# Two graph layers on one core: layer 1's three edge stages merged into one loop, one-hots stored by the first pass

## The chip, the core and the metric

The kernel runs on one core of a Trainium2 chip. The metric is the time of one execution on the device in microseconds (us). Five engines work side by side and meet through semaphores: PE (TensorE, matmuls), DVE (VectorE), ACT (ScalarE), POOL (GpSimd, which also issues the indirect DMAs) and SP (SyncE, which issues the plain DMAs). Sixteen DMA engines move the data.

## What is computed

3125 nodes with 256 features, 50,000 edges sorted by destination (`dst`), four heads of 64. The destinations are drawn so that low node numbers have many edges. Layer 0 is an attention over edges, summed by `src`; layer 1 one summed by `dst`, with keys, values, queries and 64 edge types. Both end in a layer norm with the layer's input added. Cut to what the change touches:

```python
Q, K, V = (enh @ Wq + bq), (enh @ Wk + bk), (enh @ Wv + bv)      # N x 4 x 64, enh = x + 0.1 * query_emb
mod_k = K[src] + 0.2 * rel_w[edge_relations][:, None, :]
scores = einsum('ehd,ehd->eh', Q[dst], mod_k) / D ** 0.5
seg_max = segment_max(scores, dst)
ex = exp(scores - seg_max[dst])
denom = segment_sum(ex, dst)
w = ex / denom[dst]
agg = segment_sum(w[:, :, None] * V[src], dst)
msgs = where(deg > 0, agg, V)
```

## The kernel before, in words

Nodes lie in 25 windows of 128 (`NW`), edges in 220 groups of 256 (`NG`, `GE`), each group two tiles of 128 edges (`TPG`) whose destinations all lie in one window. A group's rows of a table that is indexed by destination are fetched with a one-hot matrix and a matmul on the window's table; rows indexed by source are gathered by indirect DMA. Buffers are rings of `EL` = 10 slots, the loops run over 22 rounds of 10 groups, and each slot has its own semaphores. Each engine's order of instructions is written out by hand in its block. Stages are separated by a barrier over all engines.

- `prepare` projects the features of layer 0, ranks the edges and finds each group's first edge.
- `layer0_edges` (L501) makes the scores of layer 0. Per group SP loads a record table (L532) and two rows of int16, source lane and destination, broadcast to all partitions (L536); DVE compares them to get two one-hots (L548, L549); PE fetches terms and features with them (L634, L642); ACT copies the features out of PSUM (L662); POOL scatters the 256 rows to DRAM in the order of their source, one indirect DMA per tile (L677). SP may load a slot again when DVE has made the slot's one-hots of the round before (L534).
- `layer0_sum` (L685) loads those rows in order and sums them per source window; `layer0_nodes` (L820) normalises, projects queries, keys and values, keeps the queries in SBUF as three bf16 parts (`table3`) and writes keys, values and both side by side to DRAM (L861 to L866).
- `layer1_scores` (L1032): per group SP loads destination and edge type, broadcast (L1073), DVE makes two one-hots from them (L1133, L1134), PE fetches queries (L1106, six matmuls of 256 columns) and relation vectors (L1112), POOL gathers the keys, and in every second group keys and values together (L1092). DVE adds relation and keys (L1146) and multiplies by the queries (L1151); ACT sums the 64 products of a head, eight times a group (L1181). SP stores the values that came with the keys by slot (L1063).
- `segment_max` (L1187): scores and destinations are transposed so that a tile lies along a row, scanned forwards and backwards with gates at the segments' borders (L1310, L1311), tile borders are joined through a small trip to DRAM and two scans of 448 columns on four partitions (L1326, L1334), and the weights are the exponentials of score less maximum.
- `layer1_sum` (L1356): per group the values are gathered by POOL (L1402, every second group) or loaded by SP (L1388), a one-hot of f32 is made (L1470), the values are multiplied by their weights on ACT, DVE and POOL together (L1437, L1376), PE sums them by destination (L1453, f32) and DVE adds the result to the window's sums (L1492).
- `layer1_nodes` (L1514): division by the weights' sum, projection, two layer norms, output.

## Time and profile before

| | us |
|---|---|
| median of 3 runs | 2357.12 |
| lowest and highest run | 2346.06, 2358.9 |
| span of the profiled execution | 2347.1 |

The profile gives the profiled execution's span, from its first instruction to its last, and no other time of its own; the median of the runs lies 10 us above it.

| engine | busy us of the span | share |
|---|---|---|
| PE | 1717.8 | 73% |
| DVE | 1701.3 | 72% |
| POOL | 1472.0 | 63% |
| ACT | 1264.4 | 54% |

The kernel moves 386 MB, 165 GB/s on average. Since the stages don't overlap, these shares say little: the table of windows, one for each stage, is the view to begin with. A row of it gives for each engine the busy time and the instructions, then the granted TensorE clock (1.00 is 2.4 GHz, 0.50 is 1.2 GHz), the share of time in which the DMA engines were busy, and what they moved in GB/s. In the groups of instructions a line reads: line, engine, operation, output and inputs, count, then busy time in us, mean ns of one, and the idle time of the engine just before them with what ended it. SP's DMA issues are seen in the timeline as SPq.

### The profile page before, as it was taken

The page shows a single profiled execution, that of the slowest core. Times are in us where ns is not written, and L with a number is a line of the kernel's source. Part 1 is how long each engine was busy: PE and PEld are TensorE (multiplying, and loading weights), DVE is VectorE, ACT ScalarE, POOL GpSimd, SP SyncE. Part 2 cuts the span into 40 slices and gives each one's busy share as a digit, 9 for nine tenths or more (in the row PEclk, how much of TensorE's full clock was granted, in tenths as well). Part 3 has the DMA queues.
Part 4 walks back from the last instruction along what each step waited for, and adds up shares of the span by engine and source line. Part 5 has one row for each costly group of instructions (what it writes and reads, how often), then busy time and mean ns, then how long its engine had stood idle before and what let it go on. Part 6 is the DMA issues. An engine that isn't in the chain of part 4 may idle for free. (4 is left out here: it accounts for less than half of the span.)

```text
span 2347.1 us, 56323 instructions
## 1 busy us (share of the span) xinstructions
PE 1717.8 (73%) x8406; PEld 1101.3 (47%) x8407; DVE 1701.3 (72%) x5446; ACT 1264.4 (54%) x7207; POOL 1472.0 (63%) x2042
## 2 busy tenths in 40 slices
PE   7579798888888629996867777767674056666685
PEld 5456565555555426664324444444443034444452
DVE  1994487777777649998536777777776568888757
ACT  3223343333333329994336777787775068778610
POOL 2111477777777759994007777777773078888682
PEclk8778887666676669998985555565555589999955
DMA  3034366555565339993249999998994056666601
GB/s 98 6 108 150 85 170 168 155 155 153 148 150 147 94 115 270 271 268 107 90 136 256 261 264 264 265 259 266 261 254 123 1 164 179 175 178 179 134 12 43
DMA packets 405941, 386.33 MB, mean 165 GB/s; under 512 B 104368, under 2 KB 364974, under 8 KB 405766
## 3 DMA queue, kind: packets, MB, share of 16 engines
q1 hardware_dynamic: 346054, 216.70, 35.6%
q0 software_dynamic: 59840, 169.14, 22.4%
q14 instruction: 34, 0.28, 0.0%
q8 instruction: 13, 0.21, 0.0%
HBM read 271.70 MB, written 120.64 MB: 167 GB/s over the span
## 5 line engine op out<-in xcount | busy, mean ns | idle before, releaser
L677 POOL DMA_INDIRECT rows_by_src<-layer_edges_row,layer_edges_at x440 | 432.7, 983 | 145.7 <-issue 142.8
L1181 ACT ACTIVATE layer_scores_prod<-layer_scores_prod 128x64 f32<-128x64 f32 x1760 | 422.8, 241 | 137.2 <-DVE layer_scores_prod L1151 133.9
L1106 PE MATMUL layer_scores_ps_q<-all_table,layer_scores_hot 128*128 x1320 | 309.8, 404 | 175.3 <-DVE layer_scores_hot_r L1134 174.3
L1092 POOL DMA_INDIRECT layer_scores_key<-keys,layer_scores_at x220 | 208.8, 949 | 205.8 <-DVE layer_scores_at L1138 139.1
L1181 ACT ACTIVATION_READ_ACCUMULATOR layer_scores_prod<-layer_scores_prod (+1 forms) x1760 | 327.9, 186 | 0.0
L634 PE MATMUL layer_edges_ps_a<-all_table,layer_edges_hot 128*128 128x100 bf16 x1320 | 275.2, 358 | 64.9 <-DVE layer_edges_hot L549 62.3
L1453 PE MATMUL layer_sum_ps<-layer_sum_rhs,layer_sum_hot 128*128 128x261 f32 x880 | 228.9, 401 | 122.3 <-POOL layer_sum_rhs L1376 89.2
L1106 PEld LDWEIGHTS layer_scores_ps_q<-all_table,layer_scores_hot 128*128 128x128 bf16 x1320 | 163.0, 125 | 252.7 <-issue 203.6
L642 PE MATMUL layer_edges_ps_f<-all_table,layer_edges_hot 128*128 x1320 | 265.1, 356 | 9.9 <-ACT layer_edges_row L662 9.5
L767 PE MATMUL layer_sum_ps<-layer_sum_rhs,layer_sum_hot 128*128 128x260 f32 x880 | 220.5, 409 | 56.5 <-POOL layer_sum_rhs L735 56.5
L1092 POOL DMA_INDIRECT layer_scores_both<-keys_and_values,layer_scores_at x220 | 208.7, 949 | 67.1 <-issue 66.8
L1402 POOL DMA_INDIRECT layer_sum_vin<-values,layer_sum_at x220 | 215.5, 979 | 54.7 <-issue 53.6
L1453 PEld LDWEIGHTS layer_sum_ps<-layer_sum_rhs,layer_sum_hot 128*128 128x128 f32 x880 | 159.3, 193 | 191.9 <-issue 169.7
L1437 ACT ACTIVATE layer_sum_rhs<-layer_sum_vin,layer_sum_rhs 128x64 f32<-128x64 f32 x880 | 230.6, 333 | 0.0
L634 PEld LDWEIGHTS layer_edges_ps_a<-all_table,layer_edges_hot 128*128 128x128 bf16 x1320 | 149.8, 120 | 160.1 <-DVE layer_edges_terms L580 49.1
L767 PEld LDWEIGHTS layer_sum_ps<-layer_sum_rhs,layer_sum_hot 128*128 128x128 f32 x880 | 151.2, 190 | 125.9 <-issue 56.9
L642 PEld LDWEIGHTS layer_edges_ps_f<-all_table,layer_edges_hot 128*128 128x128 bf16 x1320 | 160.4, 122 | 84.2 <-issue 21.5
L752 ACT ACTIVATE layer_sum_rhs<-layer_sum_rin,layer_sum_rhs 128x64 f32<-128x64 f32 x660 | 178.1, 332 | 0.0
L1151 DVE TENSOR_TENSOR layer_scores_prod<-layer_scores_prod,layer_scores_ps_q 128x512 f32<-128x512 f32 x220 | 151.0, 686 | 7.5
L657 ACT ACTIVATE layer_edges_row<-all_edge 128x2 f32 (+1 forms) x220 | 45.6, 207 | 201.9 <-DMA rows_by_src<-layer_edges_row,layer_edges_at 201.2
L787 DVE TENSOR_SCALAR layer_sum_hot<-all_cols,layer_sum_rin 128x128 f32<-128x128 f32 x440 | 151.2, 383 | 0.0
L662 ACT ACTIVATE layer_edges_row<-layer_edges_ps_f 128x256 f32<-128x256 f32 x440 | 143.4, 382 | 0.0
(281 smaller groups left out, 3295.0 us busy)
## 6 DMA issues: line engine op xcount, KB each, us to landing
layer_sum_rin<-rows_by_src SPq DMA_DIRECT2D x220, 264.0 KB, 3.2
values_by_slot<-layer_scores_both SPq DMA_DIRECT2D x110, 260.0 KB
layer_sum_vin<-values_by_slot SPq DMA_DIRECT2D x110, 260.0 KB
layer_edges_wide<-edge_rows SPq DMA_DIRECT2D x220, 128.0 KB, 3.7
layer_scores_wide<-edge_rows SPq DMA_DIRECT2D x220, 128.0 KB
rows_by_src<-prepare_neutral SPq DMA_DIRECT2D x50, 264.0 KB
rows_by_src<-layer_edges_row,layer_edges_at POOLq DMA_INDIRECT x440
all_edge<-edge_records SPq DMA_DIRECT2D x220, 8.0 KB
```

What stands on the lines that cost most here:

```text
L634: last = nc.tensor.matmul(ps_a[b % 2][:, q, 0:NW * HEADS], hot[:, b, 0, q * P:(q + 1) * P], t.table3[:, :, k * ROWW + HD:k * ROWW + HEADS ...
L642: last = nc.tensor.matmul(ps_f[b % 2][:, q, 0:HEADS * FH], hot[:, b, 1, q * P:(q + 1) * P], feats, start=k == 0, stop=k == 2)
L677: pool.indirect_dma_start(t.rows_dram, bass.IndirectOffsetOnAxis(ap=at[:, b, q:q + 1], axis=0), row[:, b, q, :], None, bounds_check=NROWS - 1,
L752: last = nc.scalar.activation(rhs[:, b, 0, h * HD:(h + 1) * HD], rin[:, b, 0, h * HD:(h + 1) * HD], ACT.Copy, scale=rhs[:, b, 0, D + h:D + ...
L767: last = nc.tensor.matmul(ps[b % BANKS][:, 0:D + HEADS], hot[:, b, q, :], rhs[:, b, q, :], start=q == 0, stop=q == TPG - 1)
L787: last = nc.vector.tensor_scalar(hot[:, b, q, :], t.cols[:, :], rin[:, b, q, D + HEADS:D + HEADS + 1], None, ALU.is_equal)
L1092: pool.indirect_dma_start(gathered(b, q), None, t.key_dram if b % 2 == 0 else t.both_dram, bass.IndirectOffsetOnAxis(ap=at[:, b, q:q + 1], ...
L1106: nc.tensor.matmul(ps_q[b % BANKS][:, q, :], hot[:, b, q * P:(q + 1) * P], t.table3[:, bass.ds(win, 1), k * ROWW:k * ROWW + D].rearrange(" ...
L1181: last = nc.scalar.activation(terms, terms, ACT.Copy, accum_out=t.score[:, bass.ds(g * TPG + q, 1), h])
L1402: pool.indirect_dma_start(vin[:, b, q, :], None, t.val_dram, bass.IndirectOffsetOnAxis(ap=at[:, b // 2, q:q + 1], axis=0)).then_inc(val_in ...
L1437: last = nc.scalar.activation(rhs[:, b, 0, h * HD:(h + 1) * HD], vin[:, b, 0, h * HD:(h + 1) * HD], ACT.Copy, scale=rhs[:, b, 0, D + h:D + ...
L1453: last = nc.tensor.matmul(ps[b % BANKS][:, 0:D + HEADS + 1], hot[:, b, q, :], rhs[:, b, q, :], start=q == 0, stop=q == TPG - 1)
```

## The change

The three edge stages of layer 1 become one, `layer1_edges`, in which each group's keys and values are gathered together, once, into a ring of 20 slots, and the values are multiplied by their weights and summed while later groups are scored. The maximum is taken per batch of ten groups (20 tiles, 80 rows of tile and head): scans over the batch's transposed scores, joined to the running maximum of the segment that straddles the batch's border; the sums of that window are rescaled when the maximum grows. Each engine's loop runs over steps, and a step handles group u in scoring, group u-14 in turning its one-hot, u-15 in scaling, u-16 in summing and u-17 in adding to the window's sums. The one-hots of destination and edge type are made by `layer0_edges`, stored to DRAM (`hot_dram`) and loaded again; the one-hot that the sum needs is made from the stored one by a matmul with the identity and an ACT copy. POOL prepares keys, gates and borders inside `layer0_nodes`. The normed features and the values are stored to DRAM and loaded by `layer1_nodes`. POOL's preparation, some 35 instructions, is not in the diff below, which is cut to its core:

```diff
@@ layer0_edges, SP
                         sp.dma_start(wide[:, b, :, :], t.row_dram[0:2, bass.ds(e0, GE)].partition_broadcast(P)).then_inc(wide_in[b], 16)
+                        for q in range(TPG):
+                            sp.dma_start(wide_type[q * RELS:(q + 1) * RELS, b, :],
+                                         t.row_dram[2, bass.ds(e0 + q * P, P)].partition_broadcast(RELS)).then_inc(wide_in[b], 16)
+                        if not first:
+                            store(r - 1, b)
+                def store(r, b):
+                    sp.dma_start(t.hot_dram[bass.ds(EL * r + b, 1), :, :].rearrange("a p c -> (a p) c"), keep[:, b, :]).then_inc(stored[b], 16)
@@ layer0_edges, DVE, one_hots
-                    dve.wait_ge(wide_in[b], 16 * (r + 1))
+                    dve.wait_ge(wide_in[b], 48 * (r + 1))
                     dve.wait_ge(f_ready[b], r)
-                    nc.vector.tensor_scalar(hot[:, b, 0, :], wide[:, b, 0, :], t.lane[:, 0:1], None, ALU.is_equal)
-                    nc.vector.tensor_scalar(hot[:, b, 1, :], wide[:, b, 1, :], t.win_lane[:, bass.ds(g, 1)], None,
+                    dve.wait_ge(stored[b], 16 * r)
+                    nc.vector.tensor_scalar(keep[:, b, GE:KEEPW], wide_type[:, b, :], t.lane_type[:, 0:1], None, ALU.is_equal)
+                    nc.vector.tensor_scalar(hot[:, b, :], wide[:, b, 0, :], t.lane[:, 0:1], None, ALU.is_equal)
+                    nc.vector.tensor_scalar(keep[:, b, 0:GE], wide[:, b, 1, :], t.win_lane[:, bass.ds(g, 1)], None,
@@ layer0_nodes, SP
-                    sp.dma_start(t.key_dram[bass.ds(c * CW * P, CW * P), :].rearrange("(w p) m -> p w m", p=P), keys[:, :, :]).then_inc(s.k_out, 16)
...
+                    sp.dma_start(t.x_dram[chunk, :].rearrange("(w p) m -> p w m", p=P), t.x[:, bass.ds(c * CW, CW), 0:D]).then_inc(s.x_out, 16)
+                    for w in range(CW):
+                        sp.wait_ge(s.kv_kept, c * CW + w + 1)
+                        sp.wait_ge(s.flagged, c * CW + w + 1)
+                        sp.dma_start(t.kv_dram[bass.ds((c * CW + w) * P, P), :], kv[:, w, :]).then_inc(kv_out[w], 16)
@@ layer1_scores, segment_max and layer1_sum removed, layer1_edges added: SP and POOL
+                for g in range(NG):
+                    r, u = divmod(g, RING)
+                    if r:
+                        pos, count = seen(r, u, RING)
+                        sp.wait_ge(hot_up[pos], count)
+                    sp.dma_start(keep[:, u, :], t.hot_dram[g, :, :]).then_inc(hot_in[u], 16)
...
+                    if r:
+                        pos, count = seen(r, u, RING)
+                        pool.wait_ge(summed[pos], count)
+                    for q in range(TPG):
+                        pool.indirect_dma_start(kv[:, u, q, :], None, t.kv_dram,
+                                                bass.IndirectOffsetOnAxis(ap=t.at[:, g * TPG + q:g * TPG + q + 1], axis=0)).then_inc(kv_in[u], 16)
@@ PE, a step: expand, add_up, turn_hot, then a batch's transposes
+                    pe.wait_ge(hot_in[u], 16 * (r + 1))
+                    if group(r, u, 2) is not None:
+                        before, count2 = seen(r, u, 2)
+                        pe.wait_ge(multiplied[before], count2)
+                    expand_rel(u, 0).then_inc(rel_half[pos], 1)
+                    for q in range(TPG):
+                        for k in range(3):
+                            nc.tensor.matmul(ps_q[u % 2][:, q, :], keep[:, u, q * P:(q + 1) * P],
+                                             t.table3[:, bass.ds(win, 1), k * ROWW:k * ROWW + D].rearrange("p a m -> p (a m)"),
+                                             start=k == 0, stop=k == 2)
+                    pe.wait_ge(rel_half[pos], count)
+                    expand_rel(u, 1).then_inc(expanded[pos], 1)
...
+                    pe.wait_ge(hot_kept[pos], count)
+                    pe.wait_ge(scaled[pos], count)
...
+                    for q in range(TPG):
+                        last = nc.tensor.matmul(ps_a[v % 2][:, 0:SUMW], hot[:, v % 4, q * P:(q + 1) * P], kv[:, v % RING, q, D:FLAG + 1],
+                                                start=q == 0, stop=q == TPG - 1)
...
+                    for q in range(TPG):
+                        last = nc.tensor.matmul(ps_h[:, q * P:(q + 1) * P], keep[:, v, q * P:(q + 1) * P], ident[:, :], start=True, stop=True)
@@ ACT, a step: the one-hot's copy, a batch's gate, carry, factor and exponentials, then the reductions
+                        nc.scalar.activation(hot[:, (u - HOT_LAG) % 4, :], ps_h[:, 0:GE], ACT.Copy).then_inc(hot_kept[pos], 1)
...
+                        act.wait_ge(multiplied[pos], count)
                         for q in range(TPG):
+                            for h in range(HEADS):
+                                terms = kv[:, u, q, h * HD:(h + 1) * HD]
+                                last = nc.scalar.activation(terms, terms, ACT.Copy, accum_out=score[:, u // EL, u % EL * TPG + q, h:h + 1])
@@ DVE, a step
+                        dve.wait_ge(kv_in[u], 16 * TPG * (r + 1))
+                        dve.wait_ge(expanded[pos], count)
+                        tt(by_head(rows), by_head(rows), ps_r[u % 2][:, 0:TPG * HD].rearrange("p (q f) -> p q f", q=TPG).unsqueeze(2)
+                           .broadcast_to([P, TPG, HEADS, HD]), ALU.add).then_inc(with_rel[pos], 1)
+                    if group(r, u, ADD_LAG) is not None:
+                        add_group(r, u)
+                    if scoring:
+                        dve.wait_ge(with_rel[pos], count)
+                        tt(rows, rows, ps_q[u % 2][:, :, :], ALU.mult).then_inc(multiplied[pos], 1)
+                    k = batch(r, u, ENDS_LAG)
+                    if k is not None:
+                        scan_tiles(k)
+                    k = batch(r, u, CARRY_LAG)
+                    if k is not None:
+                        carry_over(k)
+                    k = batch(r, u, MAX_LAG)
+                    if k is not None:
+                        subtract_max(k)
+                    if group(r, u, SCALE_LAG) is not None:
+                        scale(r, u)
@@ DVE, scale
+                    dve.wait_ge(s.weighed, k + 1)
+                    rows = by_head(kv[:, (u - SCALE_LAG) % RING, :, D:FLAG])
+                    tt(rows[:, :, :, 0:HD], rows[:, :, :, 0:HD], rows[:, :, :, HD:VH].broadcast_to([P, TPG, HEADS, HD]), ALU.mult).then_inc(scaled[pos], 1)
@@ layer1_nodes, SP, in each of five chunks; POOL waits for val_in, DVE and POOL for x_in
+                    sp.dma_start(val[:, c * CW:(c + 1) * CW, :], t.kv_dram[chunk, D:FLAG].rearrange("(w p) m -> p w m", p=P)).then_inc(s.val_in, 16)
+                    sp.dma_start(x[:, c * CW:(c + 1) * CW, :], t.x_dram[chunk, :].rearrange("(w p) m -> p w m", p=P)).then_inc(s.x_in, 16)
```

`scan_tiles`, `carry_over` and `subtract_max` are DVE's batch work: two scans of 80 rows by 128 columns; one copy, two scans of 88 columns, and five small ops on one partition, each waiting for the one before; two more scans of 80 by 128 and two combinations. `add_group` adds PSUM to the window's sums (128x261) and, once a batch, first multiplies them by the factor. PE's and ACT's part of a batch are transposes of the scores, of the tiles' ends and of the result, and small copies between them.

## Rows read from the trace of the kernel before

**Rows 1.** Windows, one for each stage shown, and two short ones.
```profile
256.00:841.00 585.00, 480.06 (x2640) 310.24 (x2640) 426.19 (x1783) 211.87 (x1100) 432.72 (x440) 0.71 0.53 143
841.00:1085.00 244.00, 220.50 (x880) 151.17 (x880) 223.41 (x662) 203.02 (x880) 226.49 (x662) 0.95 0.85 244
1085.00:1219.00 134.00, 101.52 (x300) 46.23 (x300) 73.75 (x202) 47.05 (x156) 1.34 (x4) 0.88 0.26 86
1219.00:1795.00 576.00, 398.19 (x2640) 234.55 (x2640) 420.65 (x1327) 438.39 (x3520) 417.51 (x440) 0.55 0.90 257
1795.00:1879.00 84.00, 9.78 (x42) 7.54 (x42) 50.29 (x43) 9.15 (x14) 0.19 (x2) 0.52 0.05 1
1879.00:2225.00 346.00, 228.87 (x880) 159.28 (x880) 276.20 (x990) 264.48 (x1320) 279.89 (x331) 0.96 0.62 170
...
320.00:326.00 6.00, 6.00 (x44) 4.37 (x42) 5.04 (x21) 2.77 (x16) 4.58 (x5) 1.00 0.69 164
1500.00:1506.00 6.00, 4.15 (x26) 2.50 (x27) 3.80 (x12) 4.29 (x36) 4.67 (x5) 0.50 0.98 320
```

**Rows 2.** Groups of instructions by form, POOL's indirect DMAs.
```profile
L677 POOL DMA_INDIRECT rows_by_src<-layer_edges_row,layer_edges_at x440 | 432.7, 983 | 145.7 <-issue 142.8 <-DVE layer_edges_row L591 2.9
...
L1092 POOL DMA_INDIRECT layer_scores_both<-keys_and_values,layer_scores_at x220 | 208.7, 949 | 67.1 <-issue 66.8 <-DMA values_by_slot<-layer_scores_both 0.3
```

**Rows 3.** Waits of all engines from 300 to 800 us: total, times, longest.
```profile
ACT layer_edges_row L657 <- DMA rows_by_src<-layer_edges_row,layer_edges_at: 195.5, 161, 2.9
POOL rows_by_src L677 <- issue: 117.0, 384, 0.3
```

**Rows 4.** Timeline of SP's queue in layer0_edges and layer0_nodes: start, duration.
```profile
607.27 0.38 SPq L532 DMA_DIRECT2D all_edge<-edge_records  x1
607.90 0.38 SPq L536 DMA_DIRECT2D layer_edges_wide<-edge_rows  x1
609.17 0.38 SPq L532 DMA_DIRECT2D all_edge<-edge_records  x1
...
1150.24 0.40 SPq L861 DMA_DIRECT2D keys<-layer_nodes_keys  x1
1150.86 0.39 SPq L862 DMA_DIRECT2D values<-all_val  x1
1151.43 0.94 SPq L865 DMA_DIRECT2D keys_and_values<-layer_nodes_keys  x1
```

**Rows 5.** Timeline of DVE in layer1_sum.
```profile
1962.17 0.43 DVE L1492 TENSOR_TENSOR all_acc<-all_acc,layer_sum_ps 128x261 f32 x1
1962.51 0.48 DVE L1470 TENSOR_SCALAR layer_sum_hot<-all_cols,all_local 128x128 f32<-128x128 f32 x2
```

**Rows 6.** Groups of instructions by form, DVE.
```profile
L1151 DVE TENSOR_TENSOR layer_scores_prod<-layer_scores_prod,layer_scores_ps_q 128x512 f32<-128x512 f32 x220 | 151.0, 686 | 7.5
...
L1492 DVE TENSOR_TENSOR all_acc<-all_acc,layer_sum_ps 128x261 f32 x220 | 93.6, 425 | 50.4 <-PE layer_sum_ps L1453 35.2 <-issue 12.0
...
L1376 DVE TENSOR_TENSOR layer_sum_rhs<-layer_sum_vin,layer_sum_rhs 128x256 f32<-128x256 f32 x110 | 54.2, 492 | 8.9 <-ACT layer_sum_rhs L1431 8.9
...
L1310 DVE TENSOR_TENSOR_SCAN all_acc<-all_acc,segment_max_val 128x1792 f32<-128x1792 f32 x1 | 3.9, 3892 | 0.0
...
L570 DVE SCALAR_TENSOR_TENSOR layer_edges_at_f<-all_edge,all_trash,all_valid x100 | 22.3, 223 | 17.1 <-DVE all_valid L567 16.4 <-issue 0.7
```

**Rows 7.** Timeline of PE in layer0_edges, layer1_scores and layer1_sum.
```profile
320.08 0.86 PE L642 MATMUL layer_edges_ps_f<-all_table,layer_edges_hot 128*128 x6
...
1499.99 1.46 PE L1106 MATMUL layer_scores_ps_q<-all_table,layer_scores_hot 128*128 x6 [0.43 <-DVE layer_scores_hot_r L1134]
...
1962.42 2.00 PE L1453 MATMUL layer_sum_ps<-layer_sum_rhs,layer_sum_hot 128*128 128x261 f32 x8 [1.09 <-POOL layer_sum_rhs L1376]
```

**Rows 8.** Groups of instructions by form, POOL in layer1_nodes.
```profile
L1619 POOL TENSOR_TENSOR layer_nodes_shifted<-all_x,layer_nodes_beta 128x1280 f32 x4 | 11.9, 2973 | 0.0
```

**Rows 9.** The page's list of DMA issues: KB each, us to landing.
```profile
layer_sum_rin<-rows_by_src SPq DMA_DIRECT2D x220, 264.0 KB, 3.2
```

More of the change, by code:

```diff
@@ L539, in _ @@
                     turn(r, False)
+                for b in range(EL):
+                    sp.wait_ge(hot_made[b], NG // EL)
+                    store(NG // EL - 1, b)
+                for b in range(EL):
+                    sp.wait_ge(stored[b], 16 * (NG // EL))
             @block.vector
@@ L844, in layer0_nodes @@
         qres = sb("qres", [P, CW, D], F32)
-        keys = sb("keys", [P, CW, D], F32)
+        kv = sb("kv", [P, CW, KVW], F32)
+        ends = sb("ends", [1, NT], F32)
+        whole = sb("whole", [1, NT], F32)
+        joined = sb("joined", [1, NT + 1], F32)
+        begins = sb("begins", [1, NB], F32)
+        begins_all = sb("begins_all", [P, NB], F32)
+        turned_keys = t.edge[:, :, :].rearrange("p n c -> p (n c)")[0:ROWS, 0:NB * P].rearrange("p (b e) -> p b e", e=P)
         ps_x = [psum(f"ps_x{b}", [P, 512]) for b in range(4)]
@@ new lines, in _ @@
+                step_done(ts(begins[:, :], begins[:, :], float(NO_KEY), None, ALU.add))
+                step_done(pool.partition_broadcast(begins_all[:, :], begins[:, :]))
+                step_done(tt(t.straddles[:, :], t.win_lane[:, 0::EL], begins_all[:, :], ALU.subtract))
+                ts(t.straddles[:, :], t.straddles[:, :], 0.0, float(HD) ** -0.5, ALU.is_equal, ALU.mult)
+                step_done(pool.memset(t.tile_gate[:, :, :, :, :], -BIG))
+                flags(2)
+                for d in range(2):
+                    step_done(tt(ends[:, :], whole[:, :], joined[:, d:NT + d], ALU.mult))
+                    step_done(ts(ends[:, :], ends[:, :], 1.0, BIG, ALU.subtract, ALU.mult))
+                    by_tile = ends[:, :].rearrange("p (b n) -> p b n", n=TB)
+                    if d == 1:
+                        by_tile = by_tile[:, :, ::-1]
+                    step_done(copy(t.tile_gate[:, :, d, :, 1:TB + 1], by_tile.unsqueeze(2).broadcast_to([1, NB, HEADS, TB])))
@@ L881, in _ @@
+                for c in range(3, CH):
+                    flags(c)
             @block.vector
             def _(dve):
-                dve.wait_ge(s.pad_zero, 3)
+                dve.wait_ge(s.pad_zero, 2)
                 def norm(c):
@@ new lines, with seen, group, batch @@
+HOT_LAG, SCALE_LAG, SUM_LAG, ADD_LAG = 14, 15, 16, 17
+GATE_LAG, ENDS_LAG, CARRY_LAG, MAX_LAG, WEIGH_LAG = 8, 11, 12, 13, 14
+def seen(r, u, lag=0):
+    v = u - lag
+    return v % EVENTS, RING // EVENTS * r + v // EVENTS + 1
+def group(r, u, lag=0):
+    g = RING * r + u - lag
+    return g if not isinstance(g, int) or 0 <= g < NG else None
+def batch(r, u, lag):
+    if (u - lag) % EL:
+        return None
+    k = 2 * r + (u - lag) // EL
+    return k if not isinstance(k, int) or 0 <= k < NB else None
@@ L1094, in _ @@
[L1094 removed]
+                for g in range(NG):
+                    r, u = divmod(g, RING)
+                    if r:
[4 more added lines that the diff above has]
+                                                bass.IndirectOffsetOnAxis(ap=t.at[:, g * TPG + q:g * TPG + q + 1], axis=0)).then_inc(kv_in[u], 16)
@@ L1115, in _, with expand_rel @@
-                rounds(pe, NG // EL, turn)
+                pe.wait_ge(s.set, 3)
+                pe.wait_ge(s.ident_set, 1)
+                def expand_rel(u, q):
+                    half = slice(q * RELS, (q + 1) * RELS)
+                    for k in range(3):
+                        last = nc.tensor.matmul(ps_r[u % 2][:, q * HD:(q + 1) * HD], keep[half, u, GE:KEEPW], rel3[half, k, :],
+                                                start=k == 0, stop=k == 2)
+                    return last
@@ new lines, in add_up @@
+                def add_up(r, u):
+                    pos, count = seen(r, u, SUM_LAG)
+                    v = u - SUM_LAG
+                    pe.wait_ge(hot_kept[pos], count)
+                    pe.wait_ge(scaled[pos], count)
+                    if group(r, u, SUM_LAG + 2) is not None:
+                        before, count2 = seen(r, u, SUM_LAG + 2)
+                        pe.wait_ge(kept[before], count2)
+                    for q in range(TPG):
+                        last = nc.tensor.matmul(ps_a[v % 2][:, 0:SUMW], hot[:, v % 4, q * P:(q + 1) * P], kv[:, v % RING, q, D:FLAG + 1],
+                                                start=q == 0, stop=q == TPG - 1)
+                    last.then_inc(summed[pos], 1)
@@ new lines, in turn_hot @@
+                def turn_hot(r, u):
+                    pos, count = seen(r, u, HOT_LAG)
+                    v = (u - HOT_LAG) % RING
+                    if group(r, u, HOT_LAG + 1) is not None:
+                        before, count2 = seen(r, u, HOT_LAG + 1)
+                        pe.wait_ge(hot_kept[before], count2)
+                    for q in range(TPG):
+                        last = nc.tensor.matmul(ps_h[:, q * P:(q + 1) * P], keep[:, v, q * P:(q + 1) * P], ident[:, :], start=True, stop=True)
+                    last.then_inc(hot_up[pos], 1)
```

800 lines of the change are left out of this document (342 added, 458 removed).

## The prediction

> **What bounds the kernel now.** I read the windows by stage first [rows 1]. The kernel runs eight stages one after the other, six of them shown, with a barrier between them, so a stage's length is its own. Layer 1's edges take three of them: scores (1219 to 1795 us), segment maximum (1795 to 1879) and sum (1879 to 2225), 1006 us together. With 220 groups of 256 edges the scores stage takes 2.6 us a group and the sum stage 1.57 us. In the scores stage the DMA engines are busy for 0.90 of the time, while no compute engine passes 0.76; POOL issues two gathers a group, 0.95 us each [rows 2]. In the maximum stage nearly everything stands still: 84 us with 50 us of DVE in it.
>
> The first pass (layer0_edges, 256 to 841 us) is the other stage that the change touches. Its waits show POOL idle almost only for "issue", 384 gaps of 0.30 us, while ACT waits 195.5 us for scatters to free a slot [rows 3]. One scatter keeps POOL busy for 983 ns [rows 2], so two of them take 2 x (0.98 + 0.30) = 2.57 us a group, 565 us for 220: **POOL's issue of scatters is the bound there**. DVE has 426 us of work in 585, ACT 212, the DMA engines are at 0.53 [rows 1]. The engine that the page doesn't count as busy, SP, is the one to watch [rows 4]: where it runs without waiting it issues a record load, 0.63 us later the row load, and 1.27 us later the next record load (a register load from memory and its checks lie in between): 1.90 us a group, of which 0.38 us each are the two DMA issues.
>
> **The change, part by part.**
>
> *First pass, SP.* Each group now issues three DMAs more: two loads of 64 partitions (edge types) and one store of the one-hots. All are dynamic, so each costs its 0.38 us and the register work around it. The nearest rows are three back-to-back dynamic stores of the node stage, which start 0.62 and 0.57 us apart [rows 4]; I take 0.58. SP then needs 1.90 + 3 x 0.58 = 3.64 us a group, more than POOL's 2.57. The store is issued behind the loads of the next round, the loads behind the wait for the slot's last one-hot ten groups back, so nothing hides SP's serial time. 220 x 3.64 = 801 us, and about 11 us from the last load to the last scatter: 812 in place of 585, **+227 us**. Lower bound: if the added issues cost no more than their 0.38 us, 3.04 us a group, +95; below that, nothing, if the engine takes them up beside the work that I count (a rival). Upper bound: 0.63 each, 3.79 us, +260.
>
> The other additions of this pass lie under that: one compare of 128 columns on DVE, 0.24 us (two take 0.48 [rows 5]), against 2.57 - 1.94 = 0.6 us of room now; 130 KB more traffic a group, a third of what the DMA engines move, at 0.53 busy. DVE's new wait (the store of the slot's last one-hots) has ten groups of lead; the PE matmuls and the scatters queue behind it, but it is SP's pace that they feel.
>
> *Layer 1 in one loop.* Per group of 256 edges, by engine:
>
> DVE. The addition of the relation is one op of 128x512 in place of two of 256, and the product with the queries is the same 128x512 as now: 0.69 us each [rows 6]. Adding the sums: 0.43 [rows 6]. Scaling the values moves wholly onto DVE, 128x512: no row has it. Twice the 256-column row, 492 ns, is 0.98; the 512-column row with one operand in PSUM is 0.69 [rows 6]. That 492 is measured beside POOL's multiplications, which are gone, so I take 0.75. Together 2.56. Successive ops start before the one ahead has ended: an addition of 0.43 us is followed after 0.34 [rows 5], so four times 0.08 come off: 2.24. The one-hot compares, two of 128 columns in the sum and two of 256 in the scores, are gone.
>
> Every ten groups DVE also does six scans, some small ops and a rescaling. A scan of 1792 columns takes 3.89 us [rows 6], 2.17 ns a column; with 0.15 fixed (an op of 4 columns takes 0.22 in all [rows 6]) four of 128 columns are 1.7 us, two of 88 columns 0.7. Two combinations of 128 columns 0.6, two moves of 160 columns 0.6, three of a few columns 0.5, the rescaling 0.43: 4.5 us. About nine of these wait for the one before; a dependent small op sits idle for 0.17 us [rows 6]: 1.5. That is 0.60 us a group; for the round trips through PE and ACT I add 0.26. **DVE needs 3.1 us a group.**
>
> POOL issues two gathers of 2080-byte rows a group. Its scatters of 1056-byte rows take 983 ns and its gathers of 2064-byte rows 949 [rows 2], so the size doesn't show: with the 0.30 us gap 2 x 1.25 = 2.5 us, under DVE. They wait for the sums of twenty groups back, which leaves some four groups, 12 us, of lead. DMA traffic falls from 656 KB to 630 KB a group (532 gathered, 98 of stored one-hots), in 3.1 us instead of 2.6, so 0.90 busy becomes about 0.75.
>
> ACT: eight reductions as now, 438 us in 220 groups [rows 1], 2.0 us; one PSUM copy of 128x256, at most half of the 0.96 us that two such and three small ops take it in a group of the first pass [rows 1]; 0.1 of batch work: 2.6 us. Under DVE, with less room than it looks: the reductions of a group start only when its product is made.
>
> PE keeps all its matmuls and adds two narrow ones that turn the one-hot. At the full clock (2.4 GHz, granted 1.00) six matmuls of 264 columns take 0.86 us and eight f32 records of the sum 2.00, so 1.0 for a group's four [rows 7]; with 0.3 for the relations and 0.2 for the turns, 2.4 us. At 1.2 GHz (granted 0.50) the six take 1.46 us [rows 1, 7]; with the rest nearly doubled likewise, 4.3. The clock is therefore a rival below.
>
> The loop: the first 17 groups, in which nothing is summed yet, go at POOL's 2.5 us, 43 us; 203 x 3.1 = 629; the last 17 steps, without scoring but with the last batch's chain laid bare, about 40; for stretches at the low clock 15. 727 us in place of 1006: **-279 us**. The loads of the relation table and the first gathers overlap, as now.
>
> *Small terms.* POOL's preparation of gates and keys in the node stage handles some 20,000 columns; at the 2.3 ns a column of its addition of 1280 [rows 8] that is 46 us, in a stage of 134 in which POOL does 1.3 [rows 1]. ACT's and PE's first steps queue behind its first five ops, about 10 us, which pass while DVE normalises the first chunk: nothing; without that cover, 10. Six smaller stores a chunk take the place of four and move fewer bytes: -2. In the last stage POOL's first product now waits for 650 KB of values; a load of 264 KB lands 3.2 us after its issue [rows 9], so some 7 us on the chain that ends the kernel: +7.
>
> **The sum.** 2347 + 227 - 279 + 5 = 2300 us of span. The page gives the span alone; the median of the runs, 2357, lies 10 us above it, so 2310 us.
>
> **Where a rule and the rows part.** The Trainium skill, "DMA: Bandwidth & Descriptors", section "Issuing engines are not separate DMA queues", says that issuing from several engines only saves the sequencer's time to start a DMA, "usually small relative to the DMA itself". By that rule the three added issues weigh little, the first pass stays at POOL's pace and the kernel would come to about 2090 us; the SP rows above, 0.57 to 0.62 us from issue to issue, speak against it. The Trainium skill, "VectorE: DVE Perf Modes", section "The TRN2 errata", gives (N + 151) / 0.96 ns for an f32 tensor_tensor, 0.69 us at 512 columns; with that for the scaling the loop would take 12 us less. No row here shows that op alone.
>
> **Rivals.**
> 1. *SP keeps up.* The first pass stays at 2.57 us a group and only the merged loop counts: 2310 - 227 + 8 = 2090. For it: SP's added DMAs are small. Against: they are serial on one queue, and the 1.90 us have no idle in them. A milder form, 3.0 to 3.3 us, gives 2170 to 2235. 15%.
> 2. *PE at the low clock (ends slower).* The scores stage ran at 0.55 of the clock, layer0_edges at 0.71, both sum stages at 0.95 and 0.96 [rows 1]. The merged loop has the matmuls of both kinds. If PE, at 4.3 us a group when low, is low half of the time, the loop's period is (3.1 + 4.3) / 2 = 3.7 and the loop 844 us: about 2430. For it: expansion of the next group queues on PE behind the sum, which waits for DVE's last op of the step before. Against: low, PE would be busy without a pause, and the stage in which it is busiest, 220 of 244 us, has 0.95. The point of change is a period of 3.35 us: above it the whole is slower than before. 17%.
> 3. *DVE dearer than counted.* Scaling at 0.98 and 0.2 us more of waiting each group: 3.5 us, +80: 2390, slower. 13%.
> 4. *Gathers bind.* If DVE needs less than 2.5 us, the loop goes at POOL's pace, about 600 us: 2185. It needs DVE without its batch work. 5%.
> That leaves 50% for the forecast, which with its own bounds (SP 3.5 to 3.75, loop 3.0 to 3.3) spans 2265 to 2350.
>
> **The numbers.** A difference of 0.5%, 12 us, is about what runs of this kernel can tell from none. Nearly all of the forecast and all of rivals 1 and 4 are faster: 0.62. Rivals 2 and 3 are slower but for their mild ends: 0.28. 0.10 lies within 0.5%. The range reaches from the milder form of rival 1 to rival 2: 2195 to 2435.
>
> **What the changed profile would show.** SP's issues in the first pass without a gap, five in 3.6 us, POOL and ACT there waiting for DVE and DVE for the row loads; if POOL still has only its 0.30 us gaps, step one is wrong. In the merged loop DVE above 0.9 busy and 3.1 us from step to step, PE's clock above 0.9, gathers landed before they are wanted; if PE is busy throughout at a clock of 0.7, or DVE waits for ps_r, rival 2 is at work. The stages should last some 812 and 727 us. What would break the forecast is either of these two being off by 60 us alone.

## The result and the profile after

The changed kernel takes 2488.41 us (median; 2479.6 to 2489.94), the kernel before 2354.93 us in the same comparison: a ratio of 1.055, 95% interval 1.052 to 1.057. It is slower by 133 us where 47 us faster was forecast, and outside the range. The profiled execution has a span of 2477.8 us beside 2347.1.

The windows by stage of the changed kernel (first pass, layer 0 sum, layer0_nodes, merged loop, layer1_nodes; columns as in [rows 1]):

```profile
259.50:1178.30 918.80, 565.37 (x2640) 324.84 (x2640) 461.08 (x2003) 207.12 (x1100) 429.10 (x440) 0.50 0.50 122
1178.30:1424.00 245.70, 219.93 (x880) 151.32 (x880) 227.70 (x663) 202.99 (x880) 227.41 (x665) 0.95 0.84 243
1424.00:1582.30 158.30, 106.48 (x324) 50.51 (x324) 90.07 (x202) 51.00 (x164) 50.79 (x55) 0.83 0.19 69
1582.30:2347.20 764.90, 621.54 (x4180) 425.77 (x4180) 592.18 (x1197) 521.80 (x3829) 451.57 (x440) 0.87 0.67 182
2347.20:2477.80 130.60, 83.78 (x200) 47.03 (x200) 83.69 (x232) 12.74 (x36) 64.47 (x80) 0.54 0.25 79
```

One border of [rows 1] was 10 us off. The first thing that belongs to the scores stage of the kernel before is this DMA, in the timeline of SP's queue:

```profile
1228.68 0.58 SPq L1059 DMA_DIRECT2D layer_scores_rel<-in_L_gnn_rel_w  x1
```

so layer0_nodes ended there and not at 1219, and layer 1's edges took 997 us, not 1006. With that:

| stage | before | after | difference | forecast |
|---|---|---|---|---|
| first pass (layer0_edges) | 585 | 919 | +334 | +227 |
| layer0_nodes | 141 | 158 | +17 | -2 |
| layer 1's edges | 997 | 765 | -232 | -279 |
| layer1_nodes | 121 | 131 | +9 | +7 |
| preparation, layer 0 sum | 503 | 505 | +2 | 0 |

Of the 178 us of miss 107 are the first pass's, 47 the loop's and 19 the node stage's. In the first pass the compute engines have little more to do than before (DVE 461 us instead of 426, ACT 207 instead of 212; PE's 2640 matmuls take 565 instead of 480, at a granted clock of 0.50 instead of 0.71) in a stage half as long again. None of them is busy for more than 0.62 of it, so the bound is to be sought in what isn't counted as busy. SP's queue there:

```profile
500.24 0.40 SPq L544 DMA_DIRECT2D layer_edge<-edge_records  x1
500.89 0.38 SPq L548 DMA_DIRECT2D layer_edges_wide<-edge_rows  x1
501.46 1.21 SPq L550 DMA_DIRECT2D layer_edges_wide_type<-edge_rows  x2
502.89 0.40 SPq L556 DMA_DIRECT2D one_hots<-layer_edges_keep  x1
504.20 0.40 SPq L544 DMA_DIRECT2D layer_edge<-edge_records  x1
```

Five issues in 3.96 us, against two in 1.90 in [rows 4]. The two type loads take 1.43 us from the first's start to the store's. SP's own waits in the first pass are a view of their own. The kernel before has one row there, and the changed kernel, from 300 to 1100 us, has none: its SP waits for nobody.

```profile
SPq L530 <- DVEq L573: 76.9, 66, 2.7
```

The waits of all engines from 300 to 1100 us (total, times, longest):

```profile
ACT layer_edges_terms L683 <- DVEq L601: 597.0, 97, 7.5
DVE layer_edges_keep L575 <- DMA one_hots<-layer_edges_keep: 327.9, 184, 3.6
POOL rows_by_src L705 <- DVE layer_edges_row L619: 317.2, 130, 4.3
PE layer_edges_ps_a L662 <- DVE layer_edges_keep L577: 302.9, 193, 3.0
...
POOL rows_by_src L705 <- issue: 106.7, 258, 1.9
```

Every engine waits for DVE, and DVE by this list for the stored one-hots. The list alone thus names another suspect than SP's issues: the landing of a store. The first experiments have to tell the two apart.

### The profile page after: what moved, and what is told of

The parts are those of the page before. It is cut to its first block and busy times, and to the rows that moved or that the text cites. A ratio compares the mean times of both kernels' runs of the same rounds, so it can differ in the third digit from the quotient of the medians.

```text
span 2477.8 us, 51252 instructions
## 1 busy us (share of the span) xinstructions
PE 1798.0 (73%) x9048; PEld 1149.3 (46%) x9049; DVE 1605.3 (65%) x4505; ACT 1073.3 (43%) x6190; POOL 1272.5 (51%) x1763
## 5 line engine op out<-in xcount | busy, mean ns | idle before, releaser
L1238 POOL DMA_INDIRECT layer_edges_kv<-keys_and_values,all_at x440 | 451.6, 1026 | 292.0 <-PE layer_edges_ps_a L1278 171.1
L1363 ACT ACTIVATE layer_edges_kv<-layer_edges_kv 128x64 f32<-128x64 f32 x1760 | 422.0, 243 | 56.0 <-DVE layer_edges_kv L1472 55.4
L1278 PE MATMUL layer_edges_ps_a<-layer_edges_kv,layer_edges_hot 128*128 128x261 f32 x880 | 282.7, 449 | 112.9 <-issue 109.8
L1363 ACT ACTIVATION_READ_ACCUMULATOR layer_edges_kv<-layer_edges_kv 128x1 f32 x1760 | 333.0, 189 | 0.0
L670 PE MATMUL layer_edges_ps_f<-all_table,layer_edges_keep 128*128 x1320 | 330.0, 420 | 0.0
L1278 PEld LDWEIGHTS layer_edges_ps_a<-layer_edges_kv,layer_edges_hot 128*128 128x128 f32 x880 | 167.0, 211 | 149.1 <-issue 125.1
L670 PEld LDWEIGHTS layer_edges_ps_f<-all_table,layer_edges_keep 128*128 128x128 bf16 x1320 | 184.8, 140 | 88.1
L1263 PE MATMUL layer_edges_ps_q<-all_table,layer_edges_keep 128*128 x1320 | 210.8, 303 | 0.0
L794 PEld LDWEIGHTS layer_sum_ps<-layer_sum_rhs,layer_sum_hot 128*128 128x128 f32 x880 | 151.3, 190 | 104.8 <-DVE layer_sum_hot L814 53.9
L1437 DVE TENSOR_TENSOR layer_edges_kv<-layer_edges_kv 128x512 f32<-128x512 f32 x220 | 150.7, 685 | 4.8 <-DVE layer_edges_fwd L1428 3.3
```

What stands on the lines that cost most here:

```text
L670: last = nc.tensor.matmul(ps_f[b % 2][:, q, 0:HEADS * FH], keep[:, b, q * P:(q + 1) * P], feats, start=k == 0, stop=k == 2)
L794: last = nc.tensor.matmul(ps[b % BANKS][:, 0:D + HEADS], hot[:, b, q, :], rhs[:, b, q, :], start=q == 0, stop=q == TPG - 1)
L1238: pool.indirect_dma_start(kv[:, u, q, :], None, t.kv_dram, bass.IndirectOffsetOnAxis(ap=t.at[:, g * TPG + q:g * TPG + q + 1], axis=0)).the ...
L1263: nc.tensor.matmul(ps_q[u % 2][:, q, :], keep[:, u, q * P:(q + 1) * P], t.table3[:, bass.ds(win, 1), k * ROWW:k * ROWW + D].rearrange("p a ...
L1278: last = nc.tensor.matmul(ps_a[v % 2][:, 0:SUMW], hot[:, v % 4, q * P:(q + 1) * P], kv[:, v % RING, q, D:FLAG + 1], start=q == 0, stop=q = ...
L1363: last = nc.scalar.activation(terms, terms, ACT.Copy, accum_out=score[:, u // EL, u % EL * TPG + q, h:h + 1])
```

## The first pass: issues or landings

Four kernels that differ from the changed one in the first pass alone.

**a_store_act**, the store on ACT's queue:

```
 sp:   - if not first: store(r - 1, b)
 act:    last.then_inc(f_copied[b], 1)
       + act.dma_start(hot_dram[EL*r + b], keep[:, b, :]).then_inc(stored[b], 16)
```

> The store of a group's one-hots is issued by ACT, behind its PSUM copies, instead of by SP; nothing else moves. Theory SP (the first pass of the changed kernel, 919 us, is the serial time of SP's issues, 4.17 us a group, of which the store with what stands around it is 0.6 to 0.9): the stage falls by 130 to 200 us, the kernel to 2290 to 2360, and SP still has no idle gap between its issues. Rival landing (the stage is long because DVE waits for the stored one-hots to land, or because the DMA engines carry 130 KB more a group): the same bytes are stored no earlier, so the stage stays within 20 us of 919. Rival ACT (ACT takes over as the bound with the issue added to its 0.94 us of work): the stage would be longer than 919.

Measured: 2344.64 us (ratio to the kernel before 0.995, 0.993 to 0.997). 144 us less, at the lower end of what the SP theory gave. The time from POOL's first scatter to its last is 756 us (277.1 to 1032.7) where the changed kernel has 896, so an issue of the store is worth 0.64 us a group. The last two numbers of each row are the starts of the first and the last scatter, before the change and after:

```profile
L677 POOL DMA_INDIRECT rows_by_src<-layer_edges_row,layer_edges_at x440: 979/980/1216, 267.0 to 833.3; - x147
L705 POOL DMA_INDIRECT rows_by_src<-layer_edges_row,layer_edges_at x440: 971/973/1202, 274.0 to 1170.1; - x147
```

This run alone doesn't rule out the landing. On SP the store of a slot is issued one round late, behind the next round's loads; on ACT it is issued as soon as the group is done, so it also lands about ten groups earlier, which the expectation overlooked. But DVE still waits, now for what SP issues last, the type loads:

```profile
DVE layer_edges_keep L566 <- DMA layer_edges_wide_type<-edge_rows: 149.1, 118, 3.0
```

**b_types_wide**, the types as a third row of the wide load:

```
-  wide[P, EL, 2, GE], wide_type[P, EL, P]
+  wide[P, EL, 3, GE]
-  two loads wide_type[64 partitions] of row 2
+  the wide load takes rows 0:3
-  keep[:, b, GE:] = (wide_type[:, b, :] == lane_type)
+  for q in 0, 1: keep[half q, b, GE:] = (wide[half q, b, 2, q*P:(q+1)*P] == lane_type)
```

> The edge types come as a third row of the one wide load (196 KB instead of 131 KB, all partitions), the two 64-partition type loads are gone, and DVE makes the type one-hots with two compares of 64 partitions instead of one of 128; the store stays on SP. Theory SP: two issues of 0.72 us from start to start fall away, 1.43 us a group, at 220 groups -315 us less 45 us of one more DVE compare if DVE were the bound, which it isn't: the stage falls to 600 to 650 us, the kernel to 2170 to 2220. Rival bytes (DMA traffic sets the stage): the load has 33 KB more a group than the three loads had, so the stage doesn't fall, or grows. Rival store wait (DVE waits for the stored one-hots): the stage falls by less than 100 us.

Measured: 2188.31 us (0.929, 0.926 to 0.931). 300 us less, with more bytes and one DVE op more a group. SP's queue in this kernel:

```profile
504.92 0.38 SPq L543 DMA_DIRECT2D layer_edge<-edge_records  x1
505.54 0.38 SPq L547 DMA_DIRECT2D layer_edges_wide<-edge_rows  x1
506.11 0.36 SPq L552 DMA_DIRECT2D one_hots<-layer_edges_keep  x1
507.51 0.38 SPq L543 DMA_DIRECT2D layer_edge<-edge_records  x1
```

The store is still there, on SP's queue, one round late and issued last, and yet DVE's list of waits from 300 to 800 us no longer has its landing. SP waits for nobody here either. A wide load of 192 KB costs SP the same 0.38 us as one of 128 KB, while the type loads of 16 KB had cost 0.50 us each, and 0.72 from start to start: size isn't what sets the cost of an issue here.

**c_both**, both edits:

> Both edits: the store on ACT's queue and the types in the wide load, so SP has two DMA issues a group, as before the change. Theory SP: the first pass goes back to the pace of POOL's scatters, 2.6 to 2.75 us a group, 580 to 610 us; the kernel takes 2488 - 325 = about 2165 us, under both kernels. Rival bytes or store landing: the stage stays above 750 us, and the kernel above 2320.

Measured: 2186.13 us (0.927, 0.926 to 0.929), the same as b. With three issues SP needs 2.59 us a group in the rows above, with two 1.90, but the stage takes 2.7 either way. In c SP waits again, as before the change:

```profile
SPq L541 <- DVEq L590: 114.9, 87, 2.5
L695 POOL DMA_INDIRECT rows_by_src<-layer_edges_row,layer_edges_at x440: 971/972/1207, 274.9 to 866.3; - x147
```

POOL's scatters set the pace again, at 591 us from first to last where it was 566 before the change. Those 25 us issues don't explain. POOL stood idle 46.6 us for DVE's rows (L608), 2.9 before, so they come through DVE. DVE has 523 us of work instead of 426, and the DMA engines are busier (0.68 instead of 0.53); which of the two makes DVE late wasn't tried.

**d_store_twice**, the same bytes in two issues:

```
-  store keep[:, b, :]
+  store keep[0:64, b, :]; store keep[64:128, b, :]
```

> The changed kernel with the store of a group's one-hots issued by SP as two stores of 64 partitions each: the same bytes, one issue more a group. Theory SP: 0.57 to 0.75 us a group longer, 125 to 165 us, the kernel at 2615 to 2655. Rival bytes or landing: the bytes are the same and land no later, so within 15 us of 2488.

Measured: 2674.34 us (1.134, 1.130 to 1.139): 186 us more for one issue a group more, 0.84 us each, above what I gave. A store of 64 partitions also keeps SP busy longer (0.52 us, median) than the whole store (0.42). Bytes are out by b, which moves more of them in less time. Landings are out as the cause by b, where the store stayed as it was and the wait went, and by d, where SP, without a wait of its own, needs 4.9 us a group (257.9 to 1335.8 us for 219 record loads). DVE's wait for the store was real, but an effect: the store is the last issue in SP's queue, so where SP is late, the store lands latest.

## The loop: DVE, PE or the two in turn

The loop took 765 us, 3.37 us a group between 1640 and 2300 us, and DVE was busy for 0.77 of it, not 0.9. The waits of that stretch in the changed kernel:

```profile
POOL layer_edges_kv L1238 <- PE layer_edges_ps_a L1278: 168.2, 112, 3.4
ACT layer_edges_hot L1336 <- PE layer_edges_ps_h L1289: 129.1, 80, 3.0
PEld layer_edges_ps_a L1278 <- issue: 112.0, 108, 2.1
PE layer_edges_ps_a L1278 <- issue: 100.3, 95, 2.1
POOL layer_edges_kv L1238 <- issue: 85.6, 281, 0.3
DVE layer_edges_kv L1466 <- PE layer_edges_ps_r L1249: 83.4, 88, 2.9
```

PE waits ahead of the sum (L1278), POOL, ACT and DVE wait for PE. What ends PE's wait the profile doesn't show ("issue"). The order of the kernel suggests it: PE expands group u, then sums group u-16, whose scaling is DVE's last op of the step before; DVE begins its next step with the expansion that PE makes behind that sum. And PE has two speeds. The timeline of PE in c_both, whose loop is the changed kernel's:

```profile
1660.49 0.34 PE L1239 MATMUL layer_edges_ps_r<-layer_edges_rel,layer_edges_keep 64*128 64x64 bf16 x3
1660.75 1.46 PE L1253 MATMUL layer_edges_ps_q<-all_table,layer_edges_keep 128*128 x6
1662.15 0.34 PE L1239 MATMUL layer_edges_ps_r<-layer_edges_rel,layer_edges_keep 64*128 64x64 bf16 x3
1662.42 2.11 PE L1268 MATMUL layer_edges_ps_a<-layer_edges_kv,layer_edges_hot 128*128 128x261 f32 x4
1664.32 0.42 PE L1279 MATMUL layer_edges_ps_h<-layer_edges_ident,layer_edges_keep 128*128 128x128 bf16 x2
...
1673.16 0.83 PE L1253 MATMUL layer_edges_ps_q<-all_table,layer_edges_keep 128*128 x6
1673.92 0.26 PE L1239 MATMUL layer_edges_ps_r<-layer_edges_rel,layer_edges_keep 64*128 64x64 bf16 x3
1674.11 1.15 PE L1268 MATMUL layer_edges_ps_a<-layer_edges_kv,layer_edges_hot 128*128 128x261 f32 x4
```

A step is 4.2 us of PE at 1.2 GHz (the six matmuls in 1.46) and 2.4 us at 2.4 GHz (0.83). The granted clock of the loop is 0.87.

**e_lag**, on c_both, the sum one step later:

```
-  HOT_LAG, SCALE_LAG, SUM_LAG, ADD_LAG = 14, 15, 16, 17
+  HOT_LAG, SCALE_LAG, SUM_LAG, ADD_LAG = 14, 15, 17, 18
```

> Base is c_both (store on ACT, types in the wide load). In the merged loop the sum of a group on PE comes two steps after DVE's scaling instead of one (the sum lag 17, the adding lag 18), so that PE's sum doesn't wait for DVE's last op of the step before. Theory coupling (PE stands behind DVE's scaling, and DVE then behind PE's expansion, 0.4 us a group): PE no longer waits for L1268's operands, the period falls from 3.34 to 3.0 to 3.1 us, the kernel by 50 to 75 us to 2110 to 2135. Theory clock (the period is the mean of 2.9 us at the full clock and 4.3 us, PE's own serial time, at the low one): the waits of PE at full clock shrink but the low stretches stay; the kernel gains less than 30 us, and the granted clock stays near 0.85.

Measured: 2072.15 us (0.881, 0.879 to 0.883). 114 us less than c_both for one step of lag, more than either theory gave. Between the first gather and the last it is 622 us instead of 731, 2.84 us a group. The window 1340:1880 of c_both:

```profile
1340.00:1880.00 540.00, 451.52 (x2986) 309.33 (x2986) 417.67 (x853) 371.27 (x2731) 324.44 (x316) 0.85 0.66 185
```

and of e_lag, with its main waits:

```profile
1340.00:1880.00 540.00, 485.95 (x3596) 338.19 (x3595) 489.78 (x1018) 436.54 (x3288) 397.01 (x381) 0.97 0.79 222
```

```profile
POOL layer_edges_kv L1228 <- issue: 103.3, 339, 0.3
ACT layer_edges_kv L1353 <- DVE layer_edges_kv L1462: 72.7, 85, 1.9
...
POOL layer_edges_kv L1228 <- PE layer_edges_ps_a L1268: 39.8, 42, 3.3
```

PE's wait ahead of the sum and DVE's for ps_r have left the top of the list, as the order suggested, DVE is at 0.91 and the clock at 0.97. PE runs 20% more instructions in the same time (3596 instead of 2986), and at a higher granted clock. I had set coupling and clock against each other; they went together.

**i_lag_alone**, the same edit on the changed kernel with nothing else:

> The changed kernel as it was, with the longer lag of the sum alone (17 and 18 instead of 16 and 17); the first pass keeps its five issues of SP a group. Theory coupling: the lag's 114 us belong to the merged loop alone, so 2488 - 110 = 2365 to 2390, about the time of the kernel before. Rival (the loop gains only after a short first pass, by the clock that PE brings along): under half of that, 2430 or more.

Measured: 2379.1 us (1.008, 1.006 to 1.010). The lag is worth 109 us here and 114 on c_both, so it doesn't hang on the first pass. With the loop mended and the first pass not, the kernel is still no faster than the one before.

**f_half_scale**, DVE's scaling halved (the product of the second tile is left out), on c_both:

> Base is c_both. DVE scales only the first of the two tiles of a group, 128x256 instead of 128x512; the scaling of the second tile is left out. DVE has 0.27 to 0.34 us a group less. Theory DVE (DVE's serial time sets the loop, as predicted): -60 to -75 us, 2110 to 2125. Theory PE (PE's serial time at the low clock and the coupling set it): at most -25 us, and DVE's wait for ps_r grows.

Measured: 2141.74 us (0.911, 0.909 to 0.913), -44 us: between the two theories. **g_one_tile**, PE's sum halved (the second tile's is left out), on c_both:

> Base is c_both. PE sums only the first of a group's two tiles: two f32 matmul records of 261 columns instead of four, 0.55 us less at the full clock and 1.05 us less at the low one; the second tile's sum is left out. Theory PE: the period falls by 0.4 to 0.6 us, 90 to 130 us, to 2055 to 2095, DVE's share of the loop rises over 0.85. Theory DVE: PE has room to spare, so within 25 us of 2186.

Measured: 2164.92 us (0.918, 0.914 to 0.922), -21 us. Its window over the loop:

```profile
1340.00:1960.00 620.00, 501.10 (x3182) 312.33 (x3182) 494.95 (x1014) 444.14 (x3250) 379.01 (x375) 0.76 0.68 191
```

About a quarter of PE's work of a step was taken away, and the clock fell to 0.76, from 0.86 in the same stretch of c_both: PE gave back most of the gain by running slower, being busy for 2.67 us a group (187.5 groups) instead of 2.84 (182.5). By my text that outcome was to speak for DVE; it doesn't, since DVE is no busier (0.80) than PE (0.81). Neither engine's work alone set the period; shortening either helps a little, separating them helped most.

**l_lag_half_scale**, f's edit (the same product left out) on e_lag:

> e_lag with DVE scaling only the first tile of a group, 128x256 instead of 128x512; the scaling of the second tile is left out. Theory DVE (with the coupling gone DVE's serial time sets the loop, 55 of 60 us busy): -0.25 to -0.34 us a group until PE's and POOL's 2.5 us bind, so -35 to -70 us, 2000 to 2037. Theory PE (PE's serial time, 54 of 60 us busy, sets it): within 20 us of 2072.

Measured: 2053.71 us (0.871, 0.869 to 0.873), -18 us, where f had -44. By my text that outcome is PE's, and DVE's serial time isn't what sets the loop of e_lag: from 1340 to 1880 us DVE is busy for 0.85 now (0.91 in e_lag) and PE for 0.92 (0.90). By estimate the loop is near three bounds at once after the lag: PE 2.4 us plus batch work, POOL 2.5, DVE some 2.6, under a period of 2.84.

## The node stage

In layer0_nodes the first chunk's root is behind the copies of the turned keys in ACT's queue, and these are behind POOL's first five ops. The timeline of the changed kernel:

```profile
1443.38 1.28 ACT L1053 ACT_TABLE_LOAD   x1
1443.45 4.84 POOL L941 TENSOR_TENSOR all_gate<-layer_edge 80x2794 bf16<-80x2794 f32 x1 [5.99 <-ACT layer_nodes_ends L1087]
1444.68 0.21 ACT L1053 ACTIVATE layer_nodes_rstd<-layer_nodes_var_eps 128x5 f32<-128x5 f32 x1
1444.92 0.19 DVE L1000 RECIPROCAL layer_nodes_rstd<-layer_nodes_rstd 128x5 f32<-128x5 f32 x1 [14.17 <-ACT layer_nodes_rstd L1053]
1445.15 11.67 DVE L1003 TENSOR_SCALAR all_x<-layer_nodes_v,layer_nodes_mean_var,layer_nodes_rstd 128x256 f32<-128x256 f32 x5
1448.38 7.28 POOL L942 TENSOR_SCALAR all_gate<-all_gate 80x2794 bf16<-80x2794 bf16 x1
...
1471.03 1.70 DVE L1003 TENSOR_SCALAR all_x<-layer_nodes_v,layer_nodes_mean_var,layer_nodes_rstd 128x256 f32<-128x256 f32 x5
```

DVE waits 14.2 us for the root. And its five ops then take 11.67 us beside POOL's two, where the same five take 1.70 a chunk later.

**h_root_first**, on c_both: `root(0)` moved ahead of ACT's loop over the key banks.

> Base is c_both. In layer0_nodes ACT makes the first chunk's root ahead of its seven copies of the turned keys, which wait for POOL's first five ops, instead of behind them. Theory order: DVE's 14.8 us of waiting for the root go, the kernel gains 8 to 15 us. Rival: POOL's gate work is what slows the chunk (DVE's five normalising ops take 11.7 us beside it where they take 1.7 later): then the ops collide with POOL's earlier ones and the gain is under 5 us.

Measured: 2163.78 us (0.921, 0.916 to 0.926), -22 us. From the last scatter to the first gather, which holds the layer 0 sum and this stage, the traces have 413.5 us in c_both and 400.9 in h: 13 us of it are the order's. The loop was 11 us shorter too, which the edit doesn't explain.

**j_lag_root**, the two together:

> e_lag with h_root_first's order of ACT in layer0_nodes. The two edits lie in different stages: 2072 - 22 = 2050, 2043 to 2057. If h's gain came from the loop's clock after it and not from the stage, 2065 or more.

Measured: 2067.15 us (0.877, 0.875 to 0.879), a miss of what I gave: 5 us below e_lag. It lies where my text put the case that h's gain was the loop's and not the stage's, but the trace says otherwise. The stretch is again 11 us shorter than e_lag's (401.0 and 412.0), but in j's profiled execution the first pass began at 267.3 us and in e's at 257.9, behind a stage that both share. That start lies between 257 and 267 us in these traces, so I take it that medians of four runs can't tell two kernels apart that differ by 10 us. That h's gain and j's agree rests on the stretch in the traces.

**k_gate_act**, on j, the 80x2794 multiplication on ACT:

```
 pool: - tensor_scalar(gate[:, :, 1:P], gate[:, :, 1:P], BIG, mult)
 act:  + wait for POOL's subtraction; activation(gate, gate, Copy, scale=BIG)
```

> j_lag_root with the multiplication of the gates (80x2794 bf16) by ACT instead of POOL. Theory collision (DVE's five ops of 256 columns take 12 us beside POOL's 7.3 us tensor_scalar where they take 1.8 elsewhere, because the two engines can't work side by side there): DVE's ops fall back under 4 us and the kernel gains 5 to 10 us on j_lag_root. Rival (DVE isn't on the path there, the stage being set by PE and ACT): within 3 us of j_lag_root.

Measured: 2056.39 us (0.873, 0.870 to 0.875). -11 us, but the start was at 257.4 us instead of 267.3, and the stretch shrank by only 1.4 us, to 399.6: by that the rival holds, and the 11 us of the medians fit the earlier start. DVE's ops didn't fall under 4 us either, as the theory wanted. The slow ops themselves are shown. In j, with both POOL ops:

```profile
1145.47 12.21 DVE L983 TENSOR_TENSOR layer_nodes_v<-layer_acc,layer_nodes_den 128x256 f32<-128x256 f32 x5
1145.63 4.96 POOL L931 TENSOR_TENSOR all_gate<-layer_edge 80x2794 bf16<-80x2794 f32 x1 [4.42 <-ACT layer_nodes_ends L1078]
1150.68 7.34 POOL L932 TENSOR_SCALAR all_gate<-all_gate 80x2794 bf16<-80x2794 bf16 x1
```

and in k, with one:

```profile
1135.50 6.42 DVE L983 TENSOR_TENSOR layer_nodes_v<-layer_acc,layer_nodes_den 128x256 f32<-128x256 f32 x5
1135.51 5.11 POOL L931 TENSOR_TENSOR all_gate<-layer_edge 80x2794 bf16<-80x2794 f32 x1 [4.26 <-ACT layer_nodes_ends L1078]
```

DVE's five end 1.3 us after POOL's last in k; in j they end with POOL's second. They last about as long as POOL's work does, and in this place little waits for them. The version of k is the fastest that was run of those that leave nothing out, 300 us under the kernel before.

## Why the prediction was wrong

*First pass.* The mechanism was right (SP's serial issues in place of POOL's scatters) and its size was not. The step that failed is "1.90 + 3 x 0.58 = 3.64 us a group". Measured from first to last scatter it is 896 / 219 = 4.09. The terms: the two type loads 1.43 instead of 1.16, the store 0.64 instead of 0.58, and what is left, the two old issues with the register work, 2.0 instead of 1.90. The 0.58 came from stores of whole tiles in the node stage [rows 4]; the type loads are of another form, a row spread over 64 partitions, and nothing in the trace before had it. The upper bound of 0.63 was therefore too low as well: it was the largest of the nearest rows, not a bound. Of the 107 us of miss in this stage 95 are this term's (896 where I had 801), which is enough to turn the sign; 12 are the time before the first scatter and behind the last (23 us, not 11). Of the signs that I named, SP without a wait came, and POOL and ACT waiting for DVE; DVE waited for the stored one-hots and not for the loads, which I had put down as a wait with ten groups of lead. The lead of ten groups was none: the store is issued behind the loads of the next round, in the queue that is late.

The rule that I set against it ("DMA: Bandwidth & Descriptors", "Issuing engines are not separate DMA queues", in the Trainium skill: the sequencer's time to start a DMA is usually small relative to the DMA) was right to be doubted here, for its consequence and not for its words: 0.42 us of issue is small beside the 2.8 us (median) from the store's issue to its landing, yet one issue more took 186 us, and moving one to another engine's queue took 144 us off.

*Loop.* 765 us instead of 727. These are 38 of the 47 us of miss; the other 9 are the border that I misread, which made layer 1's edges 1006 us and not 997 before the change. DVE's ops were sized well, the scaling at 0.685 us being what the formula of "VectorE: DVE Perf Modes", "The TRN2 errata", in the Trainium skill gives, 0.69, and not my 0.75. The step that failed is "DVE needs 3.1 us a group" as the period of the loop: DVE's own serial time was less (2.69 us busy a group here; in e_lag the period is 2.84), and the loop was longer since DVE and PE waited for one another and PE was at 1.2 GHz for part of it. The sign of DVE above 0.9 busy didn't come (0.77), and DVE's wait for ps_r, named for rival 2, did. This was rival 2 with the right cause in its "For it", at a third of its price (38 us over the forecast where it had 117). e_lag shows that with one step of slack the loop is under my forecast. What I missed was that a wait between two engines and PE's clock aren't separate risks: in e the first went and the second with it.

*Node stage.* "Nothing; without that cover, 10": the cover wasn't there. DVE normalises the first chunk only up to the root, which stood behind the covered work; h measures it at 13 us. The part of POOL's flags, which wait for the stores of the chunk before, wasn't tried.

*layer1_nodes.* +9 where +7 was forecast.

*Sums.* With its own bounds (3.75 us in the first pass, 3.3 in the loop) the forecast's upper end is 2375 and not 2350, and the loop of rival 2 comes to 849 us and not 844. The measured 2488 us lies above what either gives.

What stays open: what makes DVE late in the mended first pass, 25 us longer than before, and how much of e's gain is the wait and how much the clock.

## What to carry to other kernels

Price an added DMA by the queue that issues it, with a row of the same form of transfer; if none exists, the far bound must lie above the nearest rows. An edit that takes issues from a full queue (one wide load for three, a store on an idle engine's queue) is worth more than its bytes. In a software pipeline over two engines, look for pairs in which each one's first op of a step waits for the other's last op of the step before: a lag of one more step cost no measured time here and gave some 110 us.

## What was not expected of the hardware

- An issue's time on SP's queue went by the form of the transfer and not by its size: 0.57 us from start to start (0.38 busy) for a wide load of 128 KB or 192 KB over 128 partitions, 0.72 (0.50 busy) for 16 KB over 64 partitions. A store over 64 partitions, too, took SP longer (0.52 busy) than one over 128 with twice the bytes (0.42).
- Five DVE ops of 256 columns with operands in SBUF lasted 7 times as long (11.67 or 12.21 us instead of 1.70 or 1.77) beside POOL's two ops on 80x2794 elements, and 6.42 beside the shorter of the two alone.
- With half of PE's summing left out the granted clock of the loop fell from 0.86 to 0.76; with the sum one step later it rose from 0.85 to 0.97.
